# Expert weights gathered in half-slot transfers, and Wo centred earlier, in a recurrent layer with a routed feed-forward gate

## The edit

Each expert half is laid out in DRAM as two blocks of 128 x 2048, and is gathered by two indirect DMAs, each with a semaphore of its own. TensorE counts up `p_E` four times a step rather than twice, waits for each part before its four matmuls, and GpSimd refills a part as soon as its four matmuls are done. Ahead of the loop, the matmuls that sum Wo's columns move from between the two folds into the first fold, and VectorE does the second sum over Wo and the centring after two of the first tile's halves instead of after five, and ahead of the second bias row.

```diff
-        d_ew = [sem(f"d_ew{k}") for k in range(NSL)]
+        d_ew = [[sem(f"d_ew{k}_{a}") for a in range(2)] for k in range(NSL)]
...
-            def gather_hub(hc):
+            def gather(q, kind, p, a):
 
                 g.indirect_dma_start(
-                    out=ew[hub_slot(hc)][:], out_offset=None, in_=ew_h,
-                    in_offset=IndirectOffsetOnAxis(idx_of(hc % 2, hc // 2), 0),
-                    element_offset=0, bounds_check=ew_last,
-                    oob_is_err=False).then_inc(d_ew[hub_slot(hc)], 16)
...
+                    out=ew[q][:, a * 2048:(a + 1) * 2048], out_offset=None,
+                    in_=ew_h,
+                    in_offset=IndirectOffsetOnAxis(idx_of(kind, p), 0),
+                    element_offset=a * 128 * 2048, bounds_check=ew_last,
+                    oob_is_err=False).then_inc(d_ew[q][a], 16)
+
+            def gather_hub(hc, a):
+
+                gather(hub_slot(hc), hc % 2, hc // 2, a)
+
+            def gather_other(hc, a):
+                gather(other_slot(hc), 2 + hc % 2, hc // 2, a)
...
                 hc = n - ELAG
                 if 0 <= hc and hc + 4 < NHC:
-                    g.wait_ge(p_E, 2 * hc + 1)
-                    gather_hub(hc + 4)
+                    for a in range(2):
+                        g.wait_ge(p_E, 4 * hc + 1 + a)
+                        gather_hub(hc + 4, a)
                 if 0 <= hc and hc + 3 < NHC:
-                    g.wait_ge(p_E, 2 * hc + 2)
-                    gather_other(hc + 3)
+                    for a in range(2):
+                        g.wait_ge(p_E, 4 * hc + 3 + a)
+                        gather_other(hc + 3, a)
...
                     i.then_inc(p_fold, 1)
+                    if w == 0 and m == 13:
+
+                        t.wait_ge(v_accg, 1)
+                        for half, bank in ((0, E_ps), (1, O_ps)):
+                            t.matmul(bank[:, :], ones_f, yb[:, half * 512:half * 512 + 512],
+                                     start=True, stop=True).then_inc(p_cm, 1)
...
             bias_rows(1, wqp_sb)
-
-            t.wait_ge(v_accg, 1)
-            for half, bank in ((0, E_ps), (1, O_ps)):
-                t.matmul(bank[:, :], ones_f, yb[:, half * 512:half * 512 + 512],
-                         start=True, stop=True).then_inc(p_cm, 1)
             fold(1, wqp_sb, wq_sb, d_wq)
...
                     for q, nth in ((hub_slot(hc), hc // 4), (other_slot(hc), hc // 3)):
-                        t.wait_ge(d_ew[q], 16 * (nth + 1))
                         for j in range(NJ):
+                            if j % 4 == 0:
+                                t.wait_ge(d_ew[q][j // 4], 16 * (nth + 1))
                             i = t.matmul(E_ps[:, :], xnT_of(hc // 4, j, h),
                                          ew[q][:, j * 512:(j + 1) * 512],
                                          start=(q < 4 and j == 0),
                                          stop=(q >= 4 and j == NJ - 1))
-                        i.then_inc(p_E, 1)
+                            if j % 4 == 3:
+                                i.then_inc(p_E, 1)
...
             wo_acc(yb[:, 0:D], C_G, v_accg)
-            bias_row_out(1)
-            for G in range(5):
-                xn_half(G)
+            xn_half(0)
+            xn_half(1)
             wo_acc(gb[:], C_B, v_accb)
             wo_centred()
+            bias_row_out(1)
+            for G in range(2, 5):
+                xn_half(G)
             bias_col_out(1)
             out_bias()
```

More of the change, by code:

```diff
@@ L75, in build_program @@
     hyp_h = nc.dram_tensor("hyp", [128, 48], F32, kind="ExternalInput").ap()
-    ew_h = nc.dram_tensor("ew", [64 * 2 * 128, NJ * 512], F32, kind="ExternalInput").ap()
+    ew_h = nc.dram_tensor("ew", [64 * 4 * 128, 4 * 512], F32, kind="ExternalInput").ap()
     ident_h = nc.inline_tensor(np.eye(128, dtype=np.float32), "identf")
@@ L83, in build_program @@
     tab_np[:, 24] = np.arange(128)
-    tab_np[:, 25] = np.arange(128) + 128
+    tab_np[:, 25] = np.arange(128) + 256
     tab_np[:, 26] = 2 * np.arange(128)
@@ L303, in gpsimd_program @@
             own = Own(g, g_own)
-            g.reg_mov(ew_last, 64 * 2 * 128 - 1)
+            g.reg_mov(ew_last, 64 * 4 * 128 - 1)
             g.reg_mov(x_last, S - 1)
@@ L376, in gpsimd_program @@
             g.wait_ge(p_fold, 16)
-            gather_other(0)
-            gather_other(1)
+            gather_other(0, 0)
+            gather_other(0, 1)
+            gather_other(1, 0)
+            gather_other(1, 1)
             g.wait_ge(v_wo, 16)
@@ L381, in gpsimd_program @@
             g.wait_ge(p_fold, 32)
[L382 to L386, removed]
+            gather_hub(0, 0)
+            gather_hub(0, 1)
+            gather_hub(1, 0)
+            gather_hub(1, 1)
+            gather_hub(2, 0)
+            gather_hub(2, 1)
+            gather_other(2, 0)
+            gather_other(2, 1)
+            gather_hub(3, 0)
+            gather_hub(3, 1)
             for n in range(LAST):
@@ L625, in evict @@
                 if tt >= 3:
-                    s.wait_ge(p_E, 8 * (tt - 3) + (4 if h == 0 else 8))
+                    s.wait_ge(p_E, 16 * (tt - 3) + (8 if h == 0 else 16))
                 s.activation(
@@ L647, in scalar_program @@
                 if 0 <= hc < NHC:
-                    s.wait_ge(p_E, 2 * hc + 2)
+                    s.wait_ge(p_E, 4 * hc + 4)
                     if hc >= NG:
@@ L825, in gate_and_order @@
                     own.inc(v.tensor_scalar(out=idx[:, (2 + k) * NC:(3 + k) * NC],
-                                            in0=att3[:, 32:64], scalar1=256.0,
+                                            in0=att3[:, 32:64], scalar1=512.0,
                                             scalar2=tab[:, 24 + k:25 + k],
@@ L840, in gate_and_order @@
                 own.wait()
-                own.inc(v.tensor_scalar(out=idx[:, 0:NC], in0=att3[:, 0:32], scalar1=256.0,
+                own.inc(v.tensor_scalar(out=idx[:, 0:NC], in0=att3[:, 0:32], scalar1=512.0,
                                         scalar2=tab[:, 24:25], op0=ALU.mult, op1=ALU.add))
-                own.tell(v.tensor_scalar(out=idx[:, NC:2 * NC], in0=att3[:, 0:32], scalar1=256.0,
+                own.tell(v.tensor_scalar(out=idx[:, NC:2 * NC], in0=att3[:, 0:32], scalar1=512.0,
                                          scalar2=tab[:, 25:26], op0=ALU.mult, op1=ALU.add),
@@ L1091 @@
     shared["ew"] = np.ascontiguousarray(
-        f32("L0_ffn_expert_weights").reshape(64, NJ, 128, 2, 512).transpose(0, 3, 2, 1, 4)
-        .reshape(64 * 2 * 128, NJ * 512))
+        f32("L0_ffn_expert_weights").reshape(64, 2, 4, 128, 2, 512).transpose(0, 4, 1, 3, 2, 5)
+        .reshape(64 * 4 * 128, 4 * 512))
     if "nc" not in _NC_CACHE:
```

## The program it belongs to

```python
xn = _layernorm(x)                                  # x: (8, 4096, 1024) float32
# recurrent branch, chunks of 64 rows
key, value, query = xn @ Wk.T + bk, xn @ Wv.T + bv, xn @ Wq.T + bq
kp = tanh(key @ Wkp.T + bkp) * phase_scale
qp = tanh(query @ Wqp.T + bqp) * phase_scale
mem_r = cumsum_in_chunk(value * cos(kp)); mem_i = cumsum_in_chunk(value * sin(kp))
ret = (mem_r * cos(qp) + mem_i * sin(qp)) / sqrt(1024)
s = xn + _layernorm(ret, ln_g, ln_b) @ Wo.T + bo
# routed branch, chunks of 128 rows, two of 64 experts for each chunk
proj = mean_over_chunk(xn) @ hyperplanes            # 6 bits
e1 = sum((proj > 0) * powers); e2 = e1 ^ (1 << argmin(abs(proj)))
g = silu(0.5 * (xn @ expert_weights[e1] + xn @ expert_weights[e2]))
out = x + s * g
```

## Where the time went without the edit

| what | us |
| --- | --- |
| median of three runs | 1004.49 (1002.99 to 1032.34) |
| the profiled execution's own time | 1005.08 |
| its span, slowest core (core 6); all cores | 1003.4; 956.2 to 1003.4 |
| PE, DVE, ACT, POOL busy | 871.4, 790.1, 520.4, 367.1 |
| DMA queue 0 (issued by GpSimd) | 161.51 MB, 87.6% of 16 engines |
| the expert matmuls, line 608 | 246.0 busy in 1024 |
| the hub gathers, line 346, and the others, line 353 | 64 each, 1412 and 1156 ns of GpSimd for one |

### Profiler output for the unedited kernel

The page is one execution under the profiler, slowest core; times in us unless marked ns, Lnnn a source line. Parts: engine busy times, 40 slices in busy tenths (PEclk is TensorE's granted clock), DMA queues, the critical chain, the costliest instruction groups (busy, mean ns, idle before and its releaser), DMA issues.

```text
span 1003.4 us, 17773 instructions; the slowest of 8 cores (956.2 to 1003.4 us)
## 1 busy us (share of the span) xinstructions
PE 871.4 (87%) x5871; PEld 538.3 (54%) x5871; DVE 790.1 (79%) x1090; ACT 520.4 (52%) x897; POOL 367.1 (37%) x348
## 2 busy tenths in 40 slices
PE   5986996779999899978999978898999988999974
PEld 1223443646666566645656654555665655666631
DVE  6943327568999879987999987777998997999983
ACT  0000331656666556655676655555675756666630
POOL 2454001012444434443435442433444443534311
PEclk9997997899999899999999998998999999999987
DMA  9999995936999999999999999999999999999851
GB/s 269 326 198 274 169 219 88 163 63 106 189 183 175 173 201 194 167 188 209 178 185 188 191 166 192 184 184 189 189 185 188 186 188 194 188 170 175 149 115 43
DMA packets 36602, 180.10 MB, mean 179 GB/s; under 512 B 7456, under 2 KB 7584, under 8 KB 22048
## 3 DMA queue, kind: packets, MB, share of 16 engines
q0 software_dynamic: 31184, 161.51, 87.6%
q1 hardware_dynamic: 5328, 17.46, 5.6%
HBM read 327.83 MB, written 16.78 MB: 343 GB/s over the span
## 4 chain that ended last, share of the span: by engine, by line
DVE 29%; DMA 25%; issue 22%; PE 14%; ACT 6%; DVEq 1%; POOL 1%; ACTq 0%; SPq 0%; POOLq 0%
DMA xb<-x,idx 21%; DVE work L1019 6%; DVE work L977 6%; DVE work L962 5%; ACT work L698 5%; DMA out<-yb,idx 4%; DVE work L985 3%; PE E_ps L454 3%; PE O_ps L454 3%; DVE retT L999 2%; PE K_ps L468 2%; PE Q_ps L468 2%; PE V_ps L468 1%; DVE wo_sb L924 1%; DVE gb L856 1%
## 5 line engine op out<-in xcount | busy, mean ns | idle before, releaser
L608 PE MATMUL E_ps<-ew,xnT 128*128 128x512 bf16 x1024 | 246.0, 392 | 41.2 <-DMA ew<-ew,idx 40.4
L692 ACT ACTIVATE work<-work 128x1024 f32<-128x1024 f32 x64 | 67.7, 1057 | 241.3 <-DVE work L1019 241.3
L608 PEld LDWEIGHTS E_ps<-ew,xnT 128*128 128x128 bf16 x1024 | 101.2, 100 | 160.1 <-issue 61.7
L346 POOL DMA_INDIRECT ew<-ew,idx x64 | 90.4, 1412 | 176.1 <-PE E_ps L608 119.5
L977 DVE TENSOR_TENSOR_SCAN work<-mask,work 128x1024 f32<-128x1024 bf16 x64 | 146.7, 2292 | 4.6
L360 POOL DMA_INDIRECT out<-yb,idx x64 | 72.1, 1127 | 183.1 <-DVE yb L1049 165.9
L587 PE MATMUL K_ps<-xnT,wck_sb 128*128 128x256 bf16 x1024 | 134.3, 289 | 1.3 <-ACT work L665 1.3
L545 PE MATMUL O_ps<-wo_sb,retT 128*128 128x512 bf16 x512 | 123.5, 385 | 10.4 <-DVE yb L1037 10.2
L587 PE MATMUL Q_ps<-xnT,wcq_sb 128*128 128x256 bf16 x1024 | 126.5, 278 | 0.0
L587 PE MATMUL V_ps<-xnT,wv_sb 128*128 128x256 bf16 x1024 | 123.7, 275 | 0.0
L673 ACT ACTIVATE work<-work,psc 128x256 f32<-128x256 f32 x256 | 116.1, 500 | 12.1 <-ACT work L665 0.4
(11 more groups left out here) (173 smaller groups left out, 1050.7 us busy)
## 6 DMA issues: line engine op xcount, KB each, us to landing
xb<-x SPq DMA_DIRECT2D x16, 512.0 KB, 14.8
wv_sb<-x SPq DMA_DIRECT2D x8, 512.0 KB, 14.4
wo_sb<-x SPq DMA_DIRECT2D x8, 512.0 KB, 15.1
ew<-wo POOLq DMA_DIRECT2D x6, 512.0 KB, 24.8
ew<-wkp POOLq DMA_DIRECT2D x2, 1024.0 KB, 13.3
wcq_sb<-wk POOLq DMA_DIRECT2D x4, 512.0 KB, 18.7
ew<-wqp POOLq DMA_DIRECT2D x2, 1024.0 KB, 21.4
work<-wq POOLq DMA_DIRECT2D x4, 512.0 KB, 30.9
```

Source lines behind the costliest of these rows:

```text
L346: g.indirect_dma_start(out=ew[hub_slot(hc)][:], out_offset=None, in_=ew_h, in_offset=IndirectOffsetOnAxis(idx_of(hc % 2, hc // 2), 0), ele ...
L608: i = t.matmul(E_ps[:, :], xnT_of(hc // 4, j, h), ew[q][:, j * 512:(j + 1) * 512], start=(q < 4 and j == 0), stop=(q >= 4 and j == NJ - 1))
```

## Measured

Change in run time: -0.95%.

| | before | after |
| --- | --- | --- |
| median of 20 runs, us | 1005.81 | 999.11 |
| the profiled execution: span of its slowest core (core 6), us | 1003.4 | 991.7 |
| ratio after to before, 95% interval | | 0.9905 [0.9884, 0.9927] |
| first K matmul of the loop, core 6, us | 172.63 | 160.25 |
| last step's rounding subtraction on VectorE, core 6, us | 959.9 | 946.5 |

The kernel became 0.95% faster, 9.6 us by the ratio.

A forecast was written before the change was run, and what follows sets the result against it. The prediction took the kernel to be bound by its DMA engines from about 250 us to the tail. From 1004.5 us, minus 9 ahead of the loop and plus 4 for the split gave 999.5 us, range 980 to 1020.

The forecast's parts named there:

- The head, forecast at minus 9 us: Ahead of the loop: Wo centred on VectorE while TensorE still folds, removing a 9.46 us wait of two bias matmuls; minus 9 us.
- nearly all of the gain ahead of the loop would reach the end: From loop start to kernel end: first hub gathers, first refill and full queue move forward too, so nearly all 9 us arrives.
- the loop is bound by a full DMA queue: From about 250 us to the tail: DMA engines bind, share 1.00 and 1.01; expert-weight and x waits are one full queue.
- slots freed by parts gain nothing: In the loop: slots freed half a matmul group earlier only lengthen the queue, since bytes do not change; no gain.
- The price of the split, forecast at 4 us: In the software DMA queue: expert-row packets become twice as many; some 10 us at most, taken as 4 us.
- a bound of 10: Upper limit on the split's packet cost in the software queue: 13,900 x 11 / 16, some 10 us at most.
- 13,900 more packets at 11 ns: Software queue: about 13,900 expert-row packets double, each costing roughly 11 ns by a straight line through both queues' mean packets.
- GpSimd has room: GpSimd issues twice as many gathers but has room, being busy about 20 of 50 us; no time added.
- The sum: Whole kernel: 1004.5 - 9 + 4 = 999.5 us; faster by over 2% 0.15, within 2% 0.65, slower 0.20.

## Afterwards

### Why the time came out as predicted, and which steps did not

**The main cause.** The loop starts 12.4 us earlier: on core 6, the slowest, the first K matmul moved from 172.63 to 160.25 us, because Wo is centred while TensorE folds and no longer behind it. With that move alone (the Wo move below), whole-slot gathers kept, cores 0 to 3 ended 11.6 us earlier than the kernel before [10.1 to 13.2]. The split of the gathers works against it: alone it made the same cores 4.3 us later [3.0 to 8.7]. The whole change measured 0.9905 of before [0.9884, 0.9927], 9.6 us.

**The head, forecast at minus 9 us, was mis-sized.** The forecast counted only the 9.46 us for which the two bias matmuls ahead of the loop waited on the centring of Wo. The measured 12.4 us on core 6 are those 9.5, plus 1.7 us because the stretch from the bias matmuls to the first K shrank from 172.63 - 169.08 = 3.55 to 160.25 - 158.43 = 1.82 us, plus 1.1 us because the last fold now starts at 154.74 instead of 155.86, for a reason that is not shown. Over the eight cores the first K came 9.4 to 14.0 us earlier. The 1.7 us are the clock: in 169 to 172.6 us before, behind the idle stretch, the granted clock was 0.50, the 1.2 GHz level, and after the change it is 1.00 in 158.4 to 160.2 us. The Trainium skill, "TensorE: Matmul & The Clock Gate", section "What's actually happening", says that the gate is set by how busy the array has been recently; the trace agrees, 0.50 behind the wait and 1.00 without it. A wait on TensorE was thus dearer here than its length.

**That nearly all of the gain ahead of the loop would reach the end held on the slowest core.** On core 6 the first step's rounding subtraction on VectorE came 13.0 us earlier (180.6 to 167.6), the last step's 13.4 us (959.9 to 946.5), and the span was 11.7 us shorter. Cores 0 to 3 ended only 3.0 us earlier with the full change [0.7 to 4.3].

**That the loop is bound by a full DMA queue held in part.** The share of the DMA engines between 600 and 650 us was 1.01 before and 1.03 after. With the hub refills of the changed kernel left out, about a quarter of the loop's DMA rate gone (134 against 183 GB/s on core 1), a step of core 1 fell from 12.19 to 11.70 us and no wait for a gather was left. But 11.7 us of the step are the engines' own chain, and core 2 already took (911.6 - 181.9) / 63 = 11.58 us a step before the change. The full queue costs core 1 about 4% of a step, not more.

**That slots freed by parts gain nothing held.** With two transfers for a half but whole slots waited for and refilled, the kernel was 1.4 us behind the full change, with an interval from 2.6 us behind to 1.4 us ahead. On core 6 the waits for expert rows became more and shorter, and their sum stayed: 37.9 against 40.4 us.

**The price of the split, forecast at 4 us, came out in size on cores 0 to 3, 4.3 us where the split was alone, but its working is not borne out.** The 4 us were picked under a bound of 10, from 13,900 more packets at 11 ns, so the match is partly luck. The page of the changed kernel counts 18,432 more packets than the page before, 144 for each of the 128 added transfers and 4,608 of them under 512 bytes; with the hub refills moving nothing the queue still carries all 49,616. Nor do the runs give a price for a packet: on core 1 the software queue's packets took 0.890 x 975.3 = 868 us with the Wo move alone and 0.895 x 981.2 = 878 us with two transfers and whole slots added, but also 0.883 x 994.7 = 878 us in the kernel before, which has as many packets as the first. On core 6 a step took (959.9 - 180.6) / 63 = 12.37 us before and (946.5 - 167.6) / 63 = 12.36 after, so there the loop shows no price at all. What makes cores 0 to 3 end later was not isolated.

**That GpSimd has room missed one place.** In the loop it has, busy 36 of 50 us between 250 and 300 us and 25 of 50 between 600 and 650 us on core 6. At its head it issues a burst of ten gathers in a row, and on cores 0 to 3 the first two steps lost 3 to 8 us: the stretch from the first K matmul to the first rounding subtraction took 10.2 to 15.3 us with the full change, 7.5 to 9.3 us with the Wo move alone, and 7.2 to 7.3 us with the first gathers spaced over three steps, where the four cores ended 6.2 us ahead of the kernel before instead of 3.0. The ten gathers alone do not do it: with the split but without the Wo move the stretch took 7.8 to 10.0 us. Core 6 shows no such loss with the full change (160.25 to 167.6 us), which is why the slowest core kept most of the gain.

**The sum** was minus 9 plus 4, 5 us less, and gave 999.5 us. The median measured was 999.11, but by the ratio the gain was 9.6 us, nearly twice as much, so the match to half a microsecond is luck. The head gave 3 us more than forecast on core 6, the price hardly showed on core 6, and the burst took time on cores that mostly do not set the end.

**What stays open.** Why the burst, together with the Wo move, goes with held-back instructions on cores 0 to 3 and not on cores 4 to 7 is not shown; the gaps are marked "issue" and "remote" in the trace and have no semaphore behind them. Late arrival of instructions is one candidate. The Trainium skill, "Runtime: NRT & Kernel Launch", section "Instruction fetch mechanics", says that each sequencer fetches its next block by a DMA queue of its own while it executes the current one, and that this is mostly hidden; no run here separates that cause from another, and core 1 with the gaps and core 6 without them each moved one packet of the instruction queue between 155 and 180 us.

Open too is whether the split costs something that the medians hide: in 17 of 57 executions of kernels with split gathers, one or two cores ended 12 to 90 us later than their own median although their granted clock was 0.93 or more, and in none of the 37 executions of kernels with whole-slot gathers for which every core is on record.

### What to carry to other kernels

Look ahead of the loop first: where one engine waits for another's preparation, moving that preparation under work that runs anyway shifts the whole loop, and on TensorE it saved the slow clock behind the wait too. A finer transfer lets a consumer start on the first part sooner, but here, with the DMA queue full, that was worth nothing measurable, and the split itself had a price. When two changes come together, time each alone: here one was worth 11.6 us on the cores measured and the other cost 4.3.

### What the runs showed of the hardware

In the burst ahead of the loop an indirect gather of 128 rows mostly keeps GpSimd busy for 0.98 to 0.99 us whether a row is 4096 or 2048 elements wide, with 0.3 us between two; over the whole run of core 6 the medians are 1.00 to 1.36 us. So halving the transfers nearly doubles the issuing time: the expert gathers kept GpSimd of core 6 busy for 164.4 us before and 311.3 after. A gather whose rows are out of bounds moves no rows but still counts its packets: with the hub refills left out the queue carried 119.62 MB instead of 161.53 on core 1, in the same 49,616 packets. With Wo centred early, ten gathers in a row went with delays of several microseconds on TensorE and ScalarE of cores 0 to 3, without any semaphore between them, and spacing the gathers removed the delays.
